# Projecting q and k from split parts in float32r instead of float32

**Trace summary.** The page is one execution under the profiler, slowest core; times in us unless marked ns, Lnnn a source line. Parts: engine busy times, 40 slices in busy tenths (PEclk is TensorE's granted clock), DMA queues, the critical chain, the costliest instruction groups (busy, mean ns, idle before and its releaser), DMA issues.

```text
span 178.5 us, 3092 instructions
## 1 busy us (share of the span) xinstructions
PE 171.0 (96%) x1188; PEld 103.1 (58%) x1188; DVE 129.3 (72%) x259; ACT 105.4 (59%) x176; POOL 53.7 (30%) x43
## 2 busy tenths in 40 slices
PE   7999999999999999999999999999999999999980
PEld 7577678888788844455435445444544645444750
DVE  1792637639385496868899888889988895994564
ACT  4670736466651739579586756958666665871130
POOL 1560744415040020020027008203700820558170
PEclk9999999999999999999999999999999999999997
DMA  5997387600043001600400530350032010010102
GB/s 162 347 402 293 86 229 204 193 0 0 0 93 89 0 0 24 157 0 4 109 8 3 157 79 0 117 117 0 27 90 66 0 64 0 0 59 4 59 25 95
DMA packets 7758, 15.00 MB, mean 84 GB/s; under 512 B 1088, under 2 KB 1472, under 8 KB 7744
## 3 DMA queue, kind: packets, MB, share of 16 engines
q1 hardware_dynamic: 7744, 14.82, 28.0%
HBM read 8.52 MB, written 2.10 MB: 59 GB/s over the span
## 4 chain that ended last, share of the span: by engine, by line
PE 77%; DVE 13%; ACT 3%; DMA 3%; SPq 1%; issue 1%; POOL 1%; ACTq 0%; DVEq 0%
PE acc L369 22%; PE scores L301 21%; PE acc L346 18%; DVE neg_max L552 5%; PE acc L314 5%; PE acc L395 4%; PE scores L272 4%; DVE qk_low L538 3%; ACT probs L469 3%; DMA x_nodes<-xn 3%; PE acc L379 2%; PE scores L379 1%; DVE ax L545 1%; DVE stats L633 1%; DVE ax L547 1%
## 5 line engine op out<-in xcount | busy, mean ns | idle before, releaser
L469 ACT ACTIVATE probs<-scores,neg_max 128x1024 f32<-128x1024 f32 x64 | 71.4, 1115 | 38.2 <-DVE neg_max L552 38.2
L552 DVE TENSOR_REDUCE neg_max<-scores 128x1 f32<-128x1024 f32 x64 | 75.2, 1218 | 14.2 <-PE scores L301 14.2
L369 PE MATMUL acc<-probs,ax_scaled 128*64 128x512 f32 x224 | 51.9, 598 | 0.4 <-POOL ax_scaled L666 0.4
L666 POOL TENSOR_TENSOR ax_scaled<-ax,recip 128x512 f32<-128x512 f32 x7 | 7.3, 1042 | 81.4 <-DVE recip L565 68.5
L301 PE MATMUL scores<-qk_high 64*128 64x512 f32 x64 | 29.7, 464 | 0.2
L369 PEld LDWEIGHTS acc<-probs,ax_scaled 128*64 128x64 f32 x224 | 14.7, 136 | 26.3 <-issue 25.5
L301 PE MATMUL scores<-qk_high,k_high 64*128 64x512 f32 x64 | 29.7, 464 | 0.0
L301 PE MATMUL scores<-qk_high,qk_low 64*128 64x512 f32 x64 | 24.9, 390 | 0.0
L301 PE MATMUL scores<-qk_high,k_low 64*128 64x512 f32 x64 | 24.9, 389 | 0.0
L301 PE MATMUL scores<-qk_low,k_high 64*128 64x512 f32 x64 | 24.9, 389 | 0.0
L301 PE MATMUL scores<-qk_low,qk_high 64*128 64x512 f32 x64 | 24.9, 389 | 0.0
(11 more groups left out here) (61 smaller groups left out, 232.1 us busy)
## 6 DMA issues: line engine op xcount, KB each, us to landing
adj_raw<-adjT SPq DMA_DIRECT2D x6, 512.0 KB, 4.5
x_nodes<-xn SPq DMA_DIRECT2D x8, 256.0 KB, 5.0
x_half<-xT SPq DMA_DIRECT2D x8, 256.0 KB, 2.9
k_high<-qk_high SPq DMA_DIRECT2D x16, 128.0 KB, 2.3
k_low<-qk_low SPq DMA_DIRECT2D x16, 128.0 KB, 2.3
out<-normed SPq DMA_DIRECT2D x7, 256.0 KB, 2.1
adj_raw<-adj_early SPq DMA_DIRECT2D x4, 256.0 KB, 4.7
out<-y SPq DMA_DIRECT2D x2, 128.0 KB, 1.7
```

The lines of the kernel that those rows point to most:

```text
L369: last = nc.tensor.matmul(acc[rows(h), b % 2, :], ax_scaled[:, b % 2, j, :], probs[:, b % 2, j, h * BANK:(h + 1) * BANK], start=(j == 0), ...
L469: nc.scalar.activation(probs[:, par, j, :], buffer_of(j)[:, :, :].rearrange("p h m -> p (h m)"), ACT.Exp, bias=neg_max[:, par, j:j + 1], a ...
L552: nc.vector.tensor_reduce(neg_max[:, batch % 2, j:j + 1], buffer_of(j)[:, :, :].rearrange("p h m -> p (h m)"), AX_X, ALU.max, negate=True) ...
L666: nc.gpsimd.tensor_tensor(ax_scaled[:, b % 2, :, :], ax[:, :, b * C:(b + 1) * C], recip[:, b % 2, :].unsqueeze(2).broadcast_to([P, NCH, C] ...
```

**Timings so far.**

| | before |
|---|---|
| median of 3 runs | 180.78 us (180.06 to 181.0) |
| profiled execution | 180.59 us, span 178.5 us, granted clock 0.995 |
| TensorE matmul busy | 171.0 us (96%) |
| VectorE busy | 129.3 us (72%) |
| ScalarE busy | 105.4 us (59%) |
| GpSimd busy | 53.7 us (30%) |
| chain that ended last | PE 77%, DVE 13%, ACT 3%, DMA 3% |

**Computes.**

```python
Q = einsum('bnc,oc->bno', x, Wq) + bq
K = einsum('bnc,oc->bno', x, Wk) + bk
V = einsum('bnc,oc->bno', x, Wv)
score = einsum('bnc,bmc->bnm', Q, K)
score = softmax(score, axis=1)
score = einsum('bnm,mc->bnc', score, adj)
out = einsum('bnm,bmc->bnc', score, V)
result = layernorm(x + out)
```

**Change tried.** The weights and each batch's x are split on GpSimd into a rounded float32r part and the remainder, with a copy and a subtraction. `project` then issues three products for each half, six matmuls, where it issued one float32 matmul for each half (which the trace records as two each). The products wait for `x_split` and no longer for the landing of x. There is one buffer each for `x_high` and `x_low`, so the split of a batch waits for the projection of the batch before. `load_x` waits for the split instead of the projection.

```diff
@@ -62,8 +62,13 @@
         wv_blocks = weights[:, P:2 * P]
         bias = weights[:, 2 * P:2 * P + HALVES]
 
+        w_qk_high = sb("w_qk_high", [P, P], F32R)
+        w_qk_low = sb("w_qk_low", [P, P], F32R)
+
 
         x_half = sb("x_half", [P, 2, BANK])
+        x_high = sb("x_high", [P, BANK], F32R)
+        x_low = sb("x_low", [P, BANK], F32R)
 
         qk_high = sb("qk_high", [P, 2, HALVES, BANK], F32R)
         qk_low = sb("qk_low", [P, 2, HALVES, BANK], F32R)
...
@@ -191,7 +200,7 @@
             def load_x(batch):
 
                 if batch >= 2:
-                    sp.wait_ge(projected, batch - 1)
+                    sp.wait_ge(x_split, batch - 1)
                 sp.dma_start(x_half[:, batch % 2, :], xT[batch]).then_inc(x_landed[batch % 2], 16)
 
             def load_xn(k):
@@ -261,16 +270,19 @@
         def _(pe):
             def project(batch):
 
-                pe.wait_ge(x_landed[batch % 2], (batch // 2 + 1) * 16)
+                pe.wait_ge(w_split, 1)
+                pe.wait_ge(x_split, batch + 1)
                 if batch == 1:
 
                     pe.wait_ge(qk_split, HALVES)
                 if batch > 1:
 
                     pe.wait_ge(exp_done, (batch - 2) * NCH + 6)
-                for h in range(HALVES):
-                    last = nc.tensor.matmul(scores[0][:, h, :], w_qk[rows(h), :],
-                                            x_half[rows(h), batch % 2, :], start=True, stop=True)
+                products = ((w_qk_high, x_high), (w_qk_high, x_low), (w_qk_low, x_high))
+                for n, (left, right) in enumerate(products):
+                    for h in range(HALVES):
+                        last = nc.tensor.matmul(scores[0][:, h, :], left[rows(h), :], right[rows(h), :],
+                                                start=(n == 0), stop=(n == len(products) - 1))
                 last.then_inc(projected, 1)
 
             def keys(own, other, par, h, j):
@@ -404,7 +416,6 @@
             for _ in range(WARM_UPS):
                 nc.tensor.matmul(acc[:, 0, 0:P], zeros[:, :], zeros[:, :], start=True, stop=True)
             early_adj_times_x()
-            pe.wait_ge(w_landed, 16)
             project(0)
             adj_times_x(2)
             group = 3
@@ -659,6 +670,23 @@
                 nc.gpsimd.tensor_tensor(adj_low[:, group % ADJ_BUFS, :], adj_raw[:, group % RAW_ADJ, :],
                                         bits(adj_high[:, group % ADJ_BUFS, :]), ALU.subtract).then_inc(adj_split, 1)
 
+            def split_weights():
+                pool.wait_ge(w_landed, 16)
+                nc.gpsimd.tensor_copy(w_qk_high[:, :], w_qk).then_inc(w_rounded, 1)
+                pool.wait_ge(w_rounded, 1)
+                nc.gpsimd.tensor_tensor(w_qk_low[:, :], w_qk, bits(w_qk_high[:, :]),
+                                        ALU.subtract).then_inc(w_split, 1)
+
+            def split_x(batch):
+                pool.wait_ge(x_landed[batch % 2], (batch // 2 + 1) * 16)
+                if batch > 0:
+
+                    pool.wait_ge(projected, batch)
+                nc.gpsimd.tensor_copy(x_high[:, :], x_half[:, batch % 2, :]).then_inc(x_rounded, 1)
+                pool.wait_ge(x_rounded, batch + 1)
+                nc.gpsimd.tensor_tensor(x_low[:, :], x_half[:, batch % 2, :], bits(x_high[:, :]),
+                                        ALU.subtract).then_inc(x_split, 1)
+
             def divide_ax(b):
                 pool.wait_ge(recip_done, b + 1)
                 if b >= 2:
@@ -690,8 +718,16 @@
             pool.wait_ge(constant_set, 1)
             for i in range(PIECES):
                 split_early_adj(i)
-            for group in range(EARLY_ADJ, NCH):
+            split_weights()
+            split_x(0)
+            split_adj(2)
+            split_x(1)
+            for group in range(3, 6):
                 split_adj(group)
+            split_x(2)
+            for group in range(6, NCH):
+                split_adj(group)
+            split_x(3)
             pool.wait_ge(ax_copied, NCH)
             divide_ax(0)
 
@@ -701,6 +737,8 @@
                 if b > 0:
                     center(b - 1)
                     normalize(b - 1)
+                if b + HEAD + 2 < B:
+                    split_x(b + HEAD + 2)
             center(LAST - 1)
             normalize(LAST - 1)
```

More of the change, by code:

```diff
@@ L144, in gnn_resnorm_kernel @@
         var_done = sem("var_done")
+        w_rounded = sem("w_rounded")
+        w_split = sem("w_split")
+        x_rounded = sem("x_rounded")
+        x_split = sem("x_split")
         constant_set = sem("constant_set")
```

**After the run.** Run time went up by 1.1%.

The changed kernel takes 182.38 us (median of 4 runs, 182.19 to 183.17) against 180.6 us of the kernel before (median of 4, one run more than above, 180.06 to 181.0): a ratio of 1.0114, 95% interval 1.0089 to 1.0139. It is slower by 1.8 us. The profiled execution took 182.46 us, its span is 180.4 us at a mean granted clock of 0.992.

What follows compares the result with a forecast made beforehand. The prediction took the batch loop's chain of waits through the projection as the bound, with late GpSimd splits closing a loop: 2.7 us lost, less 0.7 us gained, forecast as 182.7 us, range 181.2 to 184.0.

Steps and rivals of the forecast that it cites:

- The projection is on the path: In the batch loop the chain of waits runs through the projection, after the first aggregation burst; each batch takes 15.52 us.
- The six matmuls gain 0.18 us per batch: Projection and first score on TensorE, 1.77 us together, were to take some 1.6 us, saving about 0.18 us per batch.
- these twelve matmuls: Three products of projection and three of score, each in two halves, on TensorE; predicted at some 1.6 us together.
- the 2.28 us that it started from: Time of eighteen TensorE matmuls on rounded parts after an aggregation, before the change; basis for the estimate of 1.6 us.
- The split is 1.65 to 2.3 us, likeliest 2.0: GpSimd's copy (0.5 to 1.05 us) and subtract (half of a 128x1024 one is 1.2 us) for one batch's x.
- The slack of 0.97 us: Time from the end of GpSimd's four operations, divide to normalize (112.78), to the next projection's start (113.75).
- the lateness closes a loop: Divide waits for reciprocals following the former projection, so a late split recurs: 16.4 us a batch, three times 0.9 us lost.
- Its 9.78 us: Time by which the prediction said the reciprocals that GpSimd's divide waits for follow the former projection.
- The rival, a split of about a microsecond that the slack hides: GpSimd's split hidden, all seven projections gain 0.18 us, giving 179.5 us; any faster result had chance 0.08.
- 2.7 us lost: Predicted total cost of late projections behind GpSimd's splits of batches 5, 6 and 7, three times 0.9 us.
- 0.7 us gained: Predicted total saving on TensorE from the six matmuls in batches 1 to 4, about 0.18 us per batch.
- the 9.6 us from projection to divide: First term of the predicted loop through GpSimd: 9.6 + 4.77 + 0.05 + 2.0 = 16.4 us a batch.

**Why the prediction was right.**

The main cause of the loss: GpSimd works in order, and the split of x for batches 5, 6 and 7 stands last in its iteration, behind divide, center and normalize, so that TensorE, which projects q and k on the path that sets the end, waits for it 1.04, 1.01 and 1.03 us. With nothing changed but the place of the splits of batches 4 to 7, at the head of GpSimd's iteration, the kernel took 178.96 us instead of 182.38, and was faster than the 180.48 us of the kernel before beside it. The prediction of 182.7 us (181.2 to 184.0) was met by 182.38 us, and its mechanism held step by step; two of its terms came as close as they did partly by luck, as said below.

- **The projection is on the path.** With the splits at the head of GpSimd's iteration, and so without the wait, the kernel was 1.5 us faster than the kernel before. 0.56 us more of GpSimd work ahead of each of the three splits made the kernel lose 3.41 us instead of 1.78 us against the kernel before, about three times 0.56 more. A wait that is repaid elsewhere would not have added up.
- **The six matmuls gain 0.18 us per batch.** Projection and first score took 1.77 us before (1.06 + 0.71) and 1.62 us after where there is no wait (0.91 + 0.71). The prediction had put 1.6 us for these twelve matmuls; 12/18 of the 2.28 us that it started from is 1.52 us, and it gave no reason for the difference. Batch to batch, with the split moved to the head, it was 15.35 us against 15.52. That is 0.17 us for each of seven batches, some 1.2 us, and the kernel with the split at the head, 1.5 us faster than before (interval 1.0 to 2.0 us), shows that it is kept. With float32 matmuls put back and the waits left in, the kernel took 183.83 us.

 Chain of waits, before (the projection of batch 1, and nine pairs of score products) and after (the projection of batch 1):

```profile
24.98 0.86 PE scores L272 x4
...
32.67 2.04 PE scores L301 x18
```

```profile
24.77 0.68 PE scores L284 x6
```

 A pair of products on rounded parts takes 2.04 / 9 = 0.23 us in these rows, three pairs 0.68 us; the float32 pair takes 0.86 us, 3.8 times one such pair. So the gain is less than one pair, 0.18 us.
 The Trainium skill (FP8 and Floating Point Precision, "TensorE Precision Notes") counts four passes for a true float32 product; if a product on rounded parts is one pass, which the page doesn't say, three of them would be a quarter less, an estimate. The trace comes near it: 0.86 us to 0.68 us where the projection directly follows other matmuls on rounded parts, a fifth less.
- **The split is 1.65 to 2.3 us, likeliest 2.0.** It was 1.96 us: the copy of 128x512 took 0.61 us, where the trace before had no row and I had put 0.5 to 1.05 us, and the subtract into float32r 1.27 us; the rest is the hand-over between the two. The copy came near the low end of what I had allowed and the subtract near the high end of its rows (1.04 to 1.30 us), so that the sum is this close is partly luck.
 By the Trainium skill (GPSIMD Engine Reference, "3.1 Elementwise — side-by-side cycle accounting") a two-input operation takes about 2.6 cycles an element, with the page's 1.2 GHz an estimate of 1.11 us for 512 elements. The trace has 1.04 us for float32 outputs, and 1.27 us for the float32r output of the split. The operations of 1.04 us also have a second operand that is broadcast, and the split has none, so whether the output's type makes the difference is open.
- **The slack of 0.97 us is too little, and the lateness closes a loop.** This is why the loss comes once per batch and not once. The late projection delays the scores, these the exponentials and the reciprocals, and these GpSimd's next divide, behind which the next split stands. In the trace after, the divide starts 9.67 us after the projection (98.31 to 107.98), divide to normalize take 4.77 us, the split 1.96 us with a slight overlap, and the projection starts 0.10 us behind it: 16.45 us, where the prediction had 16.4. (Its 9.78 us runs from the projection to the divide, 98.23 to 108.01, and not to the reciprocals that it names.)
- **The rival, a split of about a microsecond that the slack hides,** would have given 179.5 us. Its mechanism is the true one for a split that is in time: with the split at the head of the iteration it was 178.96 us.

That the added GpSimd work slows VectorE or the transfers is not what happened: with all the splits done and nobody waiting for them the kernel took 180.16 us, 0.9983 times the kernel before (0.9963 to 1.0004).

The sum as predicted was 2.7 us lost less 0.7 us gained, 2.0 us net; 1.8 us was measured, and the chain of waits ends 1.84 us later in the trace after (178.22 against 176.38). From batch 4's projection to batch 7's the trace after takes 49.29 us (81.90 to 131.19), the trace before 46.53 us (82.72 to 129.25): 2.76 us lost, the waits of 3.08 us less what the matmuls of batches 4 to 6 regain. Batch 4's projection started 0.82 us earlier than before, but 0.21 us of this stood already ahead of the projection of batch 1 (24.77 against 24.98), so that batches 1 to 3 gained 0.61 us. From batch 7's projection to the end the trace after takes 0.10 us less than the trace before. So the balance is 2.76 - 0.82 - 0.10 = 1.84 us. The prediction counted batch 4's gain twice, in the 0.7 us and, by the 9.6 us from projection to divide, in the first of its three intervals; and it left out batch 7's gain. In its terms both are 0.18 us and cancel, which is luck.

Chain of waits before (the projections of batches 4 and 7, and the end), and the end of the chain after:

```profile
82.72 1.06 PE scores L272 x4
...
129.25 1.06 PE scores L272 x4
...
175.96 0.42 DVE y L647
```

```profile
177.80 0.42 DVE y L658
```

**What to carry to other kernels.**

When work is given to an engine with idle time, ask where in that engine's order it stands and what it stands behind: GpSimd was busy for 39% of the span and still came late, because the idle time lay ahead of the operations that the new one was queued behind. If those operations wait for something that the late consumer feeds, the delay returns every iteration, so price it as a loop: the sum around the cycle against the period that the others allow. And where the chain of waits says only "issue", look at every other engine for an operation that ends a constant short time before; here the subtract ended 0.10 us before the projection, with the change as made and with the added copy alike.

**What the runs showed of the hardware.**

On GpSimd the cast of 128x128 weights took 0.75 us, longer than the 0.61 us for 128x512 of x, and the subtract of 128x128 0.79 us against 1.27 to 1.30 us for four times the elements; both of the small ones ran once in each of the five kernels that split, early, with 0.75 us and 0.78 to 0.79 us each time, and why they are so long wasn't tried. Two independent casts overlap a little: with the added copy, the second starts 0.55 to 0.56 us after the first, which is shown as 0.61 us long. And the chain of waits didn't name GpSimd as the releaser, although its semaphore was what TensorE waited for: the projection started 0.10 us after the subtract's end in all three batches that waited.

Timeline of GpSimd, kernel after, the two small operations:

```profile
12.93 0.75 POOL L675 CAST w_qk_high<-weights 128x128 fp32r<-128x128 f32 x1
13.76 0.79 POOL L677 TENSOR_TENSOR w_qk_low<-weights,w_qk_high 128x128 fp32r<-128x128 f32 x1
```
